# Moving elementwise passes of the node stages of a graph network from VectorE to GpSimd and ScalarE

### What is the reference?

```python
def group_norm(x, gamma, beta, num_groups=8, eps=1e-05):
    xr = x.reshape(n, num_groups, c // num_groups)
    mu = xr.mean(-1, keepdims=True)
    var = ((xr - mu) ** 2).mean(-1, keepdims=True)
    return ((xr - mu) * rsqrt(var + eps)).reshape(n, c) * gamma + beta

# node stage "conv1"
h = silu(group_norm(segment_mean(m1), n1_g, n1_b)) + (silu(t_emb) @ tm_w + tm_b)
# node stage "conv2"; x is the input of the layer
h = silu(group_norm(segment_mean(m2), n2_g, n2_b)) + x
q, k, v = h @ qw + qb, h @ kw + kb, h @ vw + vb      # q is scaled by 16 ** -0.5
# node stage "attn": o = softmax-weighted sums of v over the edges of a node
x = x + h + group_norm(o @ ow + ob, an_g, an_b)
h = relu(layernorm(x))
# node stage "gat": sums of two softmaxes over the edges of a node
x = x + h_dst + h_neigh + h_edge_agg
```

### What does the change do?

In the stages conv1, conv2, attn and gat:
- the squares of the group norms become a ScalarE activation between two semaphores (`centred`, `squared`); in conv1 and conv2 it is the first instruction of ScalarE's step;
- GpSimd makes the bias rows of the convolutions (b2 times the node's mask) one group ahead, and adds the time embedding or the residual behind Silu;
- in conv2 ScalarE scales the queries out of PSUM and GpSimd adds the scaled bias, while VectorE keeps keys and values;
- in attn and gat GpSimd adds the rows of `more` (and an_b) into x one group ahead, and weighs the folded rows, in attn in place, in gat added into x; VectorE adds the result.

The order in which sums are rounded changes; what is computed doesn't. Two buffers (`part_e`, `qb`) and the semaphores are new; their declarations are left out below.

```diff
         link(nc.vector.scalar_tensor_tensor(y, a, 1.5, y, ALU.add, ALU.mult))
 
 
-def group_norm(nc, link, h, sq, mean, rstd, tmp, gamma):
+def group_norm(nc, link, h, sq, mean, rstd, tmp, gamma, dve, centred, squared, g):
 
 
     G = GW // D0
     mean, rstd, tmp = mean[:, 0:G], rstd[:, 0:G], tmp[:, 0:G]
     hg, sg = (v[:, :, :].rearrange("p b (g w) -> p (b g) w", w=D0) for v in (h, sq))
-    link(nc.vector.tensor_tensor(sq[:, :, :], h[:, :, :], h[:, :, :], ALU.mult))
+    dve.sem_inc(centred, 1)
+    dve.wait_ge(squared, g + 1)
     link(nc.vector.tensor_reduce(mean, sg, AX.X, ALU.add))
     link(nc.vector.tensor_scalar(mean, mean, 1.0 / D0, EPS, ALU.mult, ALU.add))
     rsqrt(nc, link, mean, rstd, tmp)
...
                 else:
                     act.copy(hT[:, :], p2[:, 0:GW]).then_inc(hT_ready, 1)
 
+            def squares(g, s):
+                act.wait_ge(centred, g + 1)
+                act.activation(sq[:, :, :], slots[s][0][:, :, :], ACT.Square).then_inc(squared, 1)
+
+            def queries(g, s):
+                over(act, tables_ready, g)
+                if g >= 2:
+                    act.wait_ge(stored[s], g // 2 * STORES)
+                act.activation(slots[s][8][:, :, :], p2b, ACT.Identity, scale=D0 ** -0.5).then_inc(q_scaled, 1)
+
             def step(g, s, prev, nxt):
                 h = slots[s][0]
                 if conv:
+                    squares(g, s)
+                    if kind == "conv2" and prev is not None:
+                        queries(prev, 1 - s)
                     if nxt is not None:
                         columns(nxt, 1 - s)
                     act.wait_ge(pre_act, g + 1)
...
                     exponents(g)
                 if kind == "attn":
                     turned_outputs(g, s)
+                    squares(g, s)
                 if prev is not None and kind in ("first", "conv1", "attn"):
                     tables(prev, 1 - s)
                 if soft and nxt is not None:
...
             link(nc.vector.tensor_tensor(fa[:, :, :], fa[:, :, :], M[:, :, :], ALU.subtract))
             link(nc.vector.tensor_tensor(fb[:, :, :], fb[:, :, :], M[:, :, :], ALU.subtract))
             dve.sem_inc(below_ready, 1)
-            link(nc.vector.tensor_tensor(x[:, :, :], x[:, :, :], more[:, :, :], ALU.add))
             dve.wait_ge(ex_ready, g + 1)
             link(nc.vector.tensor_tensor(S[:, :, :], sa, fa[:, :, :], ALU.mult))
             link(nc.vector.tensor_tensor(M[:, :, :], sf, fb[:, :, :], ALU.mult))
...
             link(nc.vector.reciprocal(M[:, :, :], S[:, :, :]))
             link(nc.vector.tensor_tensor(fa[:, :, :], fa[:, :, :], M[:, :, :], ALU.mult))
             link(nc.vector.tensor_tensor(fb[:, :, :], fb[:, :, :], M[:, :, :], ALU.mult))
+            dve.sem_inc(shares_ready, 1)
 
         def share(link, dst, rows_, f_, s0, heads, width):
             n = dst.shape[1]
...
                                          bc(f_[:, :, s0:s0 + heads].unsqueeze(3), [P, n, heads, width]), ALU.mult))
 
         def queries_keys_values(dve, g, s, link):
-            h, made = slots[s][8], slots[s][1]
+            made = slots[s][1]
             over(dve, tables_ready, g)
             if g >= 2:
                 dve.wait_ge(stored[s], g // 2 * STORES)
-            link(nc.vector.tensor_tensor(h[:, :, :], p2b, bc(row(C, "qb").unsqueeze(1), wide), ALU.add))
-            link(nc.vector.tensor_scalar(h[:, :, :], h[:, :, :], D0 ** -0.5, None, ALU.mult))
             link(nc.vector.tensor_tensor(made[:, :, 0:P], pwb[:, :, 0:P], bc(row(C, "kb").unsqueeze(1), wide), ALU.add))
             link(nc.vector.tensor_tensor(made[:, :, P:2 * P], pwb[:, :, P:2 * P], bc(row(C, "vb").unsqueeze(1), wide), ALU.add))
-            dve.sem_inc(evacuated, 1)
+            dve.sem_inc(kv_biased, 1)
 
         def vector_pass(dve, g, s, prev, link):
             x, fr, _ = inputs[g % GS]
             h = slots[s][0]
             blks = bass.ds(g * GB, GB)
-            if LOADS:
+            if LOADS and not conv:
                 dve.wait_ge(loaded[g % GS], (g // GS + 1) * LOADS)
                 settle(dve, st.passed)
             if kind == "first":
...
             if conv:
                 l = 1 if kind == "conv1" else 2
                 cg = cnt[:, :, blks]
-                link(nc.vector.tensor_tensor(h2[:, :, :], bc(row(C, f"c{l}_b2").unsqueeze(1), wide),
-                                             bc(cg[:, 1, :].unsqueeze(2), wide), ALU.mult))
                 over(dve, mapped, g)
                 link(nc.vector.tensor_tensor(h[:, :, :], p1b, bc(cg[:, 0, :].unsqueeze(2), wide), ALU.mult))
                 dve.sem_inc(sums_read, 1)
+                dve.wait_ge(bias_made, g + 1)
                 link(nc.vector.tensor_tensor(h[:, :, :], h[:, :, :], h2[:, :, :], ALU.add))
-                group_norm(nc, link, h, sq, mean, rstd, tmp, row(C, f"n{l}_g"))
+                dve.sem_inc(bias_added, 1)
+                group_norm(nc, link, h, sq, mean, rstd, tmp, row(C, f"n{l}_g"), dve, centred, squared, g)
                 link(nc.vector.tensor_tensor(h[:, :, :], h[:, :, :], bc(row(C, f"n{l}_b").unsqueeze(1), wide), ALU.add))
                 dve.sem_inc(pre_act, 1)
                 if kind == "conv2" and prev is not None:
                     queries_keys_values(dve, prev, 1 - s, link)
-                dve.wait_ge(acted, g + 1)
-                other = bc(C["te"][:, :].unsqueeze(1), wide) if kind == "conv1" else x[:, :, :]
-                link(nc.vector.tensor_tensor(x[:, :, :], h[:, :, :], other, ALU.add))
-                dve.sem_inc(h_ready, 1)
             if soft:
                 softmax_shares(dve, g, s, link)
                 over(dve, turned1, g)
...
                 for b0, b1 in HALVES:
                     bs = slice(b0, b1)
                     share(link, h[:, bs, :], p1b[:, bs, :], fa[:, bs, :], 0, H0, D0)
-                    share(link, sq[:, bs, :], fr[:, bs, 0:P], fb[:, bs, :], 0, H0, D0)
-                    link(nc.vector.tensor_tensor(h[:, bs, :], h[:, bs, :], sq[:, bs, :], ALU.add))
+                    dve.wait_ge(parts_made, 2 * g + (b0 > 0) + 1)
+                    link(nc.vector.tensor_tensor(h[:, bs, :], h[:, bs, :], fr[:, bs, 0:P], ALU.add))
                     dve.sem_inc(o_ready, 1)
-                link(nc.vector.tensor_tensor(x[:, :, :], x[:, :, :], bc(row(C, "an_b").unsqueeze(1), wide), ALU.add))
                 over(dve, mapped, g)
                 link(nc.vector.tensor_tensor(h[:, :, :], p1b, bc(row(C, "ob").unsqueeze(1), wide), ALU.add))
                 dve.sem_inc(sums_read, 1)
-                group_norm(nc, link, h, sq, mean, rstd, tmp, row(C, "an_g"))
+                group_norm(nc, link, h, sq, mean, rstd, tmp, row(C, "an_g"), dve, centred, squared, g)
+                dve.wait_ge(rest_added, g + 1)
                 link(nc.vector.tensor_tensor(x[:, :, :], x[:, :, :], h[:, :, :], ALU.add))
                 layer_norm(nc, link, st.passed, h2, x, parts, stats, mean, rstd, tmp)
                 dve.sem_inc(h_ready, 1)
...
                 share(link, h2[:, :, :], p2b, fa, H1, H1, D1)
                 dve.sem_inc(sums_read, 1)
                 link(nc.vector.tensor_tensor(h[:, :, :], h[:, :, :], h2[:, :, :], ALU.add))
+                dve.wait_ge(parts_made, g + 1)
                 link(nc.vector.tensor_tensor(h[:, :, :], h[:, :, :], x[:, :, :], ALU.add))
-                share(link, sq[:, :, :], fr[:, :, 0:P], fb, 0, H1, D1)
-                link(nc.vector.tensor_tensor(h[:, :, :], h[:, :, :], sq[:, :, :], ALU.add))
-                share(link, sq[:, :, :], fr[:, :, P:2 * P], fb, H1, H1, D1)
-                link(nc.vector.tensor_tensor(h[:, :, :], h[:, :, :], sq[:, :, :], ALU.add))
                 dve.sem_inc(evacuated, 1)
 
         if kind == "first":
...
                 for part, (b0, b1) in enumerate(RANKED):
                     pool.wait_ge(dst_gathered[part], (b1 - b0) * 16)
 
+        if kind != "first":
+            @block.gpsimd
+            def _(pool):
+                link = Chain(pool, pool_chain)
+                if kind == "conv2":
+                    pool.sem_inc(evacuated, AHEAD)
+
+                def before_silu(g):
+                    l = 1 if kind == "conv1" else 2
+                    cg = cnt[:, :, bass.ds(g * GB, GB)]
+                    if g:
+                        pool.wait_ge(bias_added, g)
+                    nc.gpsimd.tensor_tensor(h2[:, :, :], bc(row(C, f"c{l}_b2").unsqueeze(1), wide),
+                                            bc(cg[:, 1, :].unsqueeze(2), wide), ALU.mult).then_inc(bias_made, 1)
+
+                def behind_silu(g, s):
+                    x, h = inputs[g % GS][0], slots[s][0]
+                    if LOADS:
+                        pool.wait_ge(loaded[g % GS], (g // GS + 1) * LOADS)
+                    pool.wait_ge(acted, g + 1)
+                    other = bc(C["te"][:, :].unsqueeze(1), wide) if kind == "conv1" else x[:, :, :]
```

(71 more changed lines are left out.)

### What does the profiler show before the change?

One profiled execution on the slowest core, in us unless ns is written; L12 is line 12 of the kernel. 1 busy time (PEld: TensorE's weight loads), 2 busy tenths in 40 slices (PEclk: granted clock), 3 DMA queues, 4 the chain that ended last, 5 costly groups with the idle time before them and its releaser, 6 DMA issues. The chain is left out here.

```text
span 9732.3 us, 190708 instructions
## 1 busy us (share of the span) xinstructions
PE 7279.6 (75%) x44314; PEld 5870.6 (60%) x44314; DVE 6628.8 (68%) x13722; ACT 4178.2 (43%) x19386; POOL 6791.4 (70%) x6618
## 2 busy tenths in 40 slices
PE   2777777777677777777567777777637999999994
PEld 2555555555455555555456666666537888888883
DVE  5777878777687877877766666666675555555556
ACT  0555555544355545555323333333313555555552
POOL 5777777775477777777277777777606777777771
PEclk7999999998799999999779888989857999999996
DMA  4444444443344444444366666666525656666663
GB/s 131 124 127 126 127 128 128 126 126 88 107 127 127 129 124 127 128 125 128 89 187 181 185 181 184 182 183 182 154 78 129 139 136 135 135 137 135 136 136 91
DMA packets 1712722, 1325.54 MB, mean 136 GB/s; under 512 B 623557, under 2 KB 1489166, under 8 KB 1711480
## 3 DMA queue, kind: packets, MB, share of 16 engines
q1 hardware_dynamic: 1471910, 772.17, 29.3%
q0 software_dynamic: 237088, 539.87, 22.0%
q10 hardware_dynamic: 2610, 1.32, 0.1%
HBM read 1252.35 MB, written 60.09 MB: 135 GB/s over the span
## 5 line engine op out<-in xcount | busy, mean ns | idle before, releaser
L546 POOL DMA_INDIRECT conv_gath<-b,conv_idx x3232 | 3341.5, 1034 | 1164.8 <-issue 970.1
L906 POOL DMA_INDIRECT gat_gath<-g,gat_idx x1616 | 1677.3, 1038 | 735.8 <-issue 492.5
L906 POOL DMA_INDIRECT attn_gath<-kv,attn_idx x1616 | 1644.6, 1018 | 678.7 <-issue 497.1
L621 ACT ACTIVATE acc<-conv_sums,acc 128x1 f32 x3232 | 846.4, 262 | 1672.2 <-PE conv_sums L582 1305.0
L571 PE MATMUL conv_z<-conv_gath,ident 128*128 128x512 f32 x1616 | 927.6, 657 | 639.6 <-DMA conv_gath<-b,conv_idx 636.6
L582 PEld LDWEIGHTS conv_sums<-conv_hot,conv_m 128*128 128x128 f32 x6464 | 960.0, 224 | 631.3 <-issue 523.6
L582 PE MATMUL conv_sums<-conv_hot,conv_m 128*128 128x128 f32 x6464 | 1000.2, 312 | 370.2 <-ACT conv_m L635 359.5
L568 PEld LDWEIGHTS conv_z<-conv_win,conv_hotT 128*128 128x128 f32 x6464 | 906.4, 202 | 453.1 <-issue 453.1
L670 DVE TENSOR_REDUCE conv_var<-conv_sq 128x32 f32<-128x512 f32 x808 | 549.7, 680 | 781.6 <-ACT conv_sq L612 781.6
L1028 ACT COPY small<-attn_smalls 40x127 f32 x1616 | 417.4, 258 | 1428.7 <-PE attn_smalls L977 1399.2
L563 PE MATMUL conv_z<-conv_wblock,conv_ea 128*128 128x512 f32 x1616 | 924.6, 657 | 41.8 <-DMA conv_n<-in_n_b 22.6
(11 more groups left out here) (356 smaller groups left out, 15367.4 us busy)
## 6 DMA issues: line engine op xcount, KB each, us to landing
conv_win<-a SPq DMA_DIRECT2D x3232, 64.0 KB
conv_places<-places SPq DMA_DIRECT2D x202, 512.0 KB
attn_win<-q SPq DMA_DIRECT2D x1616, 64.0 KB
gat_xeT<-in_xeT SPq DMA_DIRECT2D x404, 256.0 KB
conv_gath<-b,conv_idx POOLq DMA_INDIRECT x3232
attn_places<-places SPq DMA_DIRECT2D x101, 512.0 KB
gat_places<-places SPq DMA_DIRECT2D x404, 128.0 KB
attn_gath<-kv,attn_idx POOLq DMA_INDIRECT x1616
```

The costliest lines, as they stand in the source:

```text
L546: pool.indirect_dma_start(gath[:, b.c * BQ + k, t, :], None, b_table, bass.IndirectOffsetOnAxis(ap=idx[:, b.c, k * QT + t:k * QT + t + 1], ...
L621: act.activation(acc[:, bass.ds(n0, 1)], sums[so][:, t * P:t * P + 1], ACT.Identity, bias=acc[:, bass.ds(n0, 1)]).then_inc(added, 1)
L906: pool.indirect_dma_start(gath[:, b.c * BQ + k, t, :], None, table, bass.IndirectOffsetOnAxis(ap=idx[:, b.c, k * QT + t:k * QT + t + 1], a ...
```

### How fast was the old version?

| what | value |
|---|---|
| time, median of 3 runs | 9737.86 us (9736.83 to 9742.26) |
| profiled execution: its own time, its span | 9734.04 us, 9732.3 us |
| busy over the span: TensorE, VectorE, ScalarE, GpSimd | 75%, 68%, 43%, 70% |
| stage conv1, from the first `n_conv_h` pass to the last `n_conv_x` pass | 2403.9 to 2507.6 us |
| stage conv2, the same | about 4743 to 4851.5 us |
| stage attn, first to last x + more pass (L1630), 7 groups | 7114.1 to 7292.0 us, so 29.65 us a group |
| stage gat, first to last `n_gat_h` add (L1710), 7 groups | 9635.4 to 9721.5 us, so 14.35 us a group |
| one VectorE pass of 128x896 fp32 (two tensors in) | 1.09 us |
| ScalarE Silu, 128x896 (L1595); copy of hT (L1587); conv1's table copy, 128x1792 (L1579) | 949 ns; 906 ns; 1637 ns |

### What was expected?

Only the four node stages were taken to change, paced by VectorE's serial chain, or the round trip in the convolutions. Terms summed to about -23 us, 8 given back, for 9723 us, between 9690 and 9765.

### Faster or slower?

The kernel needs nearly the same time, 0.24% more.

The changed kernel takes 9762.74 us (median of 17 runs, 9742.94 to 9777.73) where the kernel before takes 9737.69 (17 runs): ratio 1.0024, interval 1.0016 to 1.0031, so slower by about 25 us. The forecast was 9723 us. The profiled execution took 9777.79 us itself; it is 15 us above the median, so the two profiles differ by 43 us and not by 25. (9762.74 us lies inside the forecast's range, which ends at 9765, but on the slower side of the kernel before, to which the forecast gave a chance of 0.17.)

The account below looks back on a forecast made before the run.

Parts of the forecast that it names:

- Sum about -23 us in the node stages: Four node stages: conv1 0, conv2 -14, attn -9, gat 0 us; 8 us given back for hand-offs and contention.
- contention: Node stages: GpSimd and VectorE passes hold each other up; 8 us given back for this and hand-offs together.
- the strongest way to slower: attn and gat: 6 to 10 us of GpSimd work a group come back on VectorE, 9785 us; slower had chance 0.17.
- attn: -9 us forecast: attn node stage: folded shares and x + more give about 1.3 us a group, 9 us in all.
- the add of the bias an_b had filled an idle stretch: attn: the bias add filled a 2.8 us wait for TensorE, so removing it is worth nothing.
- gat: 0 forecast: gat node stage: VectorE drops five passes but waits for four on GpSimd, some 8 us behind the shares; nothing gained.
- the round trip: conv1 and conv2: Silu, GpSimd's add, transposes, hT, squares, reduction to next Silu become the cycle: 14.4 and 15.7 us.
- the seven transposes: conv1 and conv2 round trip: transposes taken at 1.73 us a group.
- the bound from the rows: GpSimd two-tensor pass of 896 columns: between about 0.85 us (memset's rate) and 2.0 (seven times the select of 128); 2.0 taken.

### Why was the prediction wrong?

- **The main cause lies outside the stages that were costed.** The forecast said that only the four node stages change and summed over them. But the edge stages behind conv2 got slower, though their code is the same. One pass of 128x128 with a scalar on GpSimd, at the start of conv2, together with GpSimd's two-tensor passes, left each later gather (an indirect DMA that GpSimd issues) slower: 957 instead of 946 ns in the attention's edge stage, 952 instead of 944 in the graph attention's. GpSimd issues gathers there without pause, and 1616 x 11 ns + 1616 x 8 ns = 31 us by the medians; the times of the whole kernels give about 20. It is shown from both sides: with only that pass moved to VectorE the changed kernel ran at 1.0000 (0.9991 to 1.0008) of before, instead of 1.0022; and the kernel before, with five small passes of both kinds added and its node stages as they were, ran at 1.0021 (1.0010 to 1.0031). The page before had the warning that the forecast left out: GpSimd 70% busy with gathers, and "issue" as what ends most of its idle time. GpSimd bounds the edge stages, which are most of the program. About 5 us of the 25 stay unexplained, within the scatter of the edge stages (that of conv1 moved by 9 us between the two profiles, with unchanged gathers).
- **"Sum about -23 us in the node stages", of which 15 were kept: it was -0.2.** The term that was mis-sized is contention. It stood in the forecast as the strongest way to slower, and 8 us were given back for it and the hand-offs together. In the groups read, a VectorE pass with two SBUF inputs that meets an elementwise GpSimd pass waits until that ends, or holds it up if it began first: 1.83 for 0.22 us at the start of attn, 1.23 and 1.62 for 0.69 and 0.56 in its sums, 1.50 for 0.22 in gat. Passes that read one of their inputs from PSUM (1.09 us), or one tensor alone (0.21 us), keep their times. That rule, the Trainium skill, "GPSIMD Engine Reference", section 8, states as contention with VectorE's instructions that have two SBUF inputs; the traces agree, and give its size. With x + more put back on VectorE, attn fell from 274.4 to 261.6 us and gat from 122.6 to 117.8, 18 us that came from fewer passes on GpSimd. As a way to slower it was priced too high, at 9785 us, and the sum behind that price isn't written out (6 and 10 us a group over seven groups would be 112 us): attn and gat together grew by 16 us.
- **attn: -9 us forecast, +6 measured.** The forecast counted 1.3 us a group for the weighing of the folded rows and the sum x + more. A group lost 1.6 us to the two stretched sums and 0.5 to the wait for GpSimd's first half, against 1.3 gained by the folded rows. x + more gained only 0.1 (from the start of the pass before it to that of the pass behind it was 1.51 us and is 1.44), since ScalarE, busy with the copy of hT for 0.92 us, makes Exp late anyway. The first group began 2.7 us later for the held passes at the start. That the add of the bias an_b had filled an idle stretch and was worth nothing was right.
- **gat: 0 forecast, +10 measured.** The four chained GpSimd passes were sized rightly, 8.5 us from shares to result, and with the hand-offs they put a group's result 0.8 us later behind its shares than before (9.95 us instead of 9.1). Leaving x + more to GpSimd gave 0.8 back, but there it stretched a small VectorE pass of the next group from 0.22 to 1.50 us, and a period grew from 14.35 to 15.7.
- **conv1 and conv2: mechanism right, size nearly.** ScalarE's squares do stand behind its copy of hT (the transposed rows), and the round trip from Silu over GpSimd's add, the transposes, hT and the squares to the next Silu sets the period: 15.7 us forecast and 15.5 measured in conv2; 14.4 forecast and 13.65 measured in conv1. The gain in conv1 comes from the seven transposes, which the forecast took at 1.73 us. They ran at a granted clock of 0.50 (1.2 GHz) and took 1.73 us in a group read before, right behind 5.17 us of idle TensorE; at 0.96 (near 2.4 GHz) they took 0.95, behind 3.93 us of idle, in a group read after. In the first profile of the changed kernel five of seven groups had them at 0.95 to 1.01 us, and the period behind such a group is 13.5 us; behind one at 1.73 it is 14.3, the forecast's 14.4. It isn't steady: in the second profile one group of seven had 0.96 and five had 1.65 to 1.73, and the stage took 124.2 us, as before, where the first had 121.4. In conv2 two small misses cancel, and that is luck: transposes of 1.0 to 1.4 us in the five middle groups, and 8.1 us instead of 7.5 from the reduction to the next Silu in the group read, where ScalarE was still copying when Silu could have begun. The price of a GpSimd pass, 2.0 us by the bound from the rows, was measured at 2.07 (its lower bound of 0.85 should have been 0.95, by a memset of 384 columns in 408 ns; nothing hung on it). The Trainium skill, "GPSIMD Engine Reference", section 3.1, gives 4497 ns for 2048 columns; by it an estimate is 1.97 us, and the trace agrees.
- **The range held by luck.** 9762.74 us is inside 9690 to 9765 by 2 us, but nothing in the forecast stood for the edge stages: the node stages came out 15 us above it and the edge stages about 25, and the direction was wrong.

The parts add up. The change in the convolutions alone ran at 1.0007 (15 us less in node stages, the gathers slow); in attn and gat alone at 1.0013 (14 us more, the gathers as before); both together at 1.0022.

What stays open is what happens inside GpSimd. The runs show that it takes both kinds of instruction: without the pass with a scalar, or with nothing added but that pass, the gathers stay at 944 to 947 ns. That a two-tensor pass has to come behind it rests on one profile (949 and 947 ns with one ahead of it and none behind), in which the number of two-tensor passes differed as well. What in these instructions does it isn't shown, and whether a later instruction would undo it wasn't tried. The Trainium skill, "GPSIMD Engine Reference", section 2.1, says that GpSimd's cores look up a software routine for every instruction; that one routine's use can slow another it doesn't say, and no run here shows where the nanoseconds go.

### What carries over to other kernels?

Before work moves to an idle engine, ask what bounds the rest of the program: where an engine issues thousands of instructions without pause, compare the minimum and the median of those instructions in stages that the change doesn't touch, for 10 ns on each can outweigh the change. A two-tensor pass on GpSimd didn't run in parallel with VectorE's passes with two SBUF inputs; here it paid only where VectorE was idle or read PSUM meanwhile. An instruction moved to an engine that works in order also inherits what stands in front of it, as the squares did.

### What did the runs show of the hardware?

- The 1616 gathers of a stage shifted as a whole (their minimum from 942 to 951 ns in the attention) with what GpSimd had executed before. The shift was still there after 1616 gathers and a node stage, was the same to the nanosecond in five profiles of four kernels (medians of 957 and 952 ns), and was absent in four others (946 or 947, 944 or 945); one more lay between, at 949 and 947.
- VectorE's pass of 56 columns stood 1.6 us for GpSimd's, while GpSimd's took 2.06 to 2.07 us beside it, its own time. With a longer VectorE pass GpSimd's suffers too: x + more took 3.00 us in gat, where it began 0.02 us behind a VectorE pass of 1.09, and 2.53 in attn, instead of 2.06.
- GpSimd's multiplications of 128x896 in which one input repeats each value along the innermost dimension took, with nothing beside them, 1.68 us (the other input a repeated row) and 1.70 (the other input full), its sums 2.07, with a repeated row too. Of 128x128, without such an input, a product and a sum took 455 and 452 ns in conv2 of the kernel with five small passes (the sum in its conv1 took 1183, for a reason that no run shows), so the difference seems to lie in the input and not in the product.
